# Two key/value groups on the two halves of TensorE's rows: score and maximum jobs as pairs of 64-row matmuls

### What is the reference?

```python
# xn = layernorm(x); Q: 32 heads of 8, K and V: 8 groups of 8, rotary embedding on Q and K
scores = jnp.einsum('bqhd,bkhd->bhqk', Q, K) / math.sqrt(D)
probs = softmax(scores)
out = jnp.einsum('bhqk,bkhd->bqhd', probs, V).reshape(b, s, H * D)
return out @ Wo.T
# feed-forward: 2 shared blocks and 8 experts of 128, top 2 of a softmax router
# return x + attention + feed-forward
```

### What does the change do?

Groups 2p and 2p + 1 share one slot of `q_stack` and `k_stack`: the 51 rows of the even group begin at row 0, those of the odd one at row 64. A job takes two of the four heads of both groups (visit v = 2p + t) where it took four heads of one group, and its two matmuls contract over 51 rows of different halves of the array. They have the same 512 columns, go into the same two banks, and are as many as before. Loads of `q_stack` and `k_stack` are as many and as large, but the first maximum job needs those of two groups. The two tiles, and so the fills of them, are half the size. The rows of `wo` are reordered on the host to match.

```diff
-        q_stack = sb("q_stack", [P, KV, 2, 2, OWN], BF16)
-        k_stack = sb("k_stack", [P, KV, S], BF16)
+        q_stack = sb("q_stack", [P, PAIRS, 2, 2, OWN], BF16)
+        k_stack = sb("k_stack", [P, PAIRS, S], BF16)
...
+            def load_k(p):
                 for half in range(2):
+                    for e in range(2):
+                        to = k_stack[e * SH + MR:e * SH + ROWS_USED, p, half * BLK:(half + 1) * BLK]
+                        sp.dma_start(to.rearrange("r (c s) -> r c s", s=CW),
+                                     rows_of(k_stacks, 2 * p + e, half * BLK // CW, (half + 1) * BLK // CW)
+                                     ).then_inc(k_in[p][half], 16)
...
             def maxima(m):
-                g, u = m // UNITS, m % UNITS
+                v, u = m // UNITS, m % UNITS
+                p, t = v // 2, v % 2
                 qt, kh, a = u // 4, u // 2 % 2, u % 2
                 if u == 0:
-                    pe.wait_ge(q_in[g], 16)
+                    pe.wait_ge(q_in[p], 32)
                 if qt == 0 and a == 0:
-                    pe.wait_ge(k_in[g][kh], 16)
-                for t in range(2):
-                    free_bank(pe, ("max", m), t)
-                    last = nc.tensor.matmul(pb((PLACE["max", m] + t) % RING),
-                                            q_stack[:, g, t, a, qt * P:(qt + 1) * P],
-                                            k_stack[:, g, kh * BLK:(kh + 1) * BLK], start=True, stop=True)
+                    pe.wait_ge(k_in[p][kh], 32)
+                for e in range(2):
+                    rows = slice(e * SH, e * SH + ROWS_USED)
+                    free_bank(pe, ("max", m), e)
+                    last = nc.tensor.matmul(pb((PLACE["max", m] + e) % RING),
+                                            q_stack[rows, p, t, a, qt * P:(qt + 1) * P],
+                                            k_stack[rows, p, kh * BLK:(kh + 1) * BLK], start=True, stop=True)
                 last.then_inc(max_ready, 1)
...
             def scores(i):
...
-                for t in range(2):
-                    free_bank(pe, ("score", i), t)
-                    last = nc.tensor.matmul(pb((PLACE["score", i] + t) % RING), k_stack[:, g, kt * P:(kt + 1) * P],
-                                            q_stack[:, g, t, :, :].rearrange("r a s -> r (a s)"), start=True, stop=True)
+                for e in range(2):
+                    rows = slice(e * SH, e * SH + ROWS_USED)
+                    free_bank(pe, ("score", i), e)
+                    last = nc.tensor.matmul(pb((PLACE["score", i] + e) % RING), k_stack[rows, p, kt * P:(kt + 1) * P],
+                                            q_stack[rows, p, t, :, :].rearrange("r a s -> r (a s)"), start=True, stop=True)
                 last.then_inc(score_ready, 1)
...
             def weigh_values(i):
...
                 for h in range(REP):
-                    a, t = h // 2, h % 2
-                    last = nc.tensor.matmul(pb(COLLECT)[h * VW:(h + 1) * VW, 0:OWN], v_aug[:, g, kt, :],
-                                            probs[:, i % PSLOTS, t * BLK + a * OWN:t * BLK + (a + 1) * OWN],
+                    e = h // 2
+                    last = nc.tensor.matmul(pb(COLLECT)[h * VW:(h + 1) * VW, 0:OWN], v_aug[:, v // 2 * 2 + e, kt, :],
+                                            probs[:, i % PSLOTS, h * OWN:(h + 1) * OWN],
                                             start=(kt == 0), stop=(kt == KT - 1))
```

More of the change, by code:

```diff
@@ L48 @@
 SH = P // 2
+PAIRS = KV // 2
+ROWS_USED = MR + SR
 KT = S // P
@@ L205, in ffn_attention @@
         stored = [sem("q_stored"), sem("k_stored")]
-        q_in = [sem(f"q_in{g}") for g in range(KV)]
-        k_in = [[sem(f"k_in{g}_{half}") for half in range(2)] for g in range(KV)]
+        q_in = [sem(f"q_in{p}") for p in range(PAIRS)]
+        k_in = [[sem(f"k_in{p}_{half}") for half in range(2)] for p in range(PAIRS)]
         vr_ready, v_kept, logits_kept, ident_kept = sem("vr_ready"), sem("v_kept"), sem("logits_kept"), sem("ident_kept")
@@ L301, in rows_of, with load_q @@
                 return by_block[first:last, g * SR:(g + 1) * SR, :].rearrange("c r s -> r c s")
[L303 to L307, removed]
-                for half in range(2):
-                    to = k_stack[MR:MR + SR, g, half * BLK:(half + 1) * BLK].rearrange("r (c s) -> r c s", s=CW)
-                    sp.dma_start(to, rows_of(k_stacks, g, half * BLK // CW, (half + 1) * BLK // CW)
-                                 ).then_inc(k_in[g][half], 16)
+            def load_q(p):
+                for e in range(2):
+                    sp.dma_start(q_stack[e * SH + MR:e * SH + ROWS_USED, p, :, :, :].rearrange("r t a s -> r (t a) s"),
+                                 rows_of(q_stacks, 2 * p + e, 0, REP)).then_inc(q_in[p], 16)
+            def load_k(p):
+                for half in range(2):
+                    for e in range(2):
[3 more added lines that the diff above has]
+                                     ).then_inc(k_in[p][half], 16)
             for part in range(3):
@@ L328, in _ @@
             sp.dma_start(mix[:, :, :], weights_by_expert.unsqueeze(0).to_broadcast((P, EXP, OWN))).then_inc(mix_in, 16)
-            for g in range(2, KV):
-                load_q(g)
-                load_k(g)
+            for p in range(2, PAIRS):
+                load_q(p)
+                load_k(p)
             sp.dma_start(w_dn[:, :, :], wdn).then_inc(w_dn_in, 16)
@@ L536, in keep_rows @@
                 for t in range(2):
-                    act.activation(q_stack[0:MR, g, t, :, :].rearrange("m a s -> m (a s)"),
+                    act.activation(q_stack[t * SH:t * SH + MR, g // 2, g % 2, :, :].rearrange("m a s -> m (a s)"),
                                    bank[t * SH:t * SH + MR, :], ACT.Copy).then_inc(rows_kept, 1)
@@ L728, in keep_rows @@
                 for t in range(2):
-                    nc.vector.tensor_copy(q_stack[0:MR, g, t, :, :].rearrange("m a s -> m (a s)"),
+                    nc.vector.tensor_copy(q_stack[t * SH:t * SH + MR, g // 2, g % 2, :, :].rearrange("m a s -> m (a s)"),
                                           bank[t * SH:t * SH + MR, :]).then_inc(rows_kept, 1)
@@ L863, in scores @@
             def scores(i):
-                g, kt = i // KT, i % KT
+                v, kt = i // KT, i % KT
+                p, t = v // 2, v % 2
                 if kt == 0:
-                    pe.wait_ge(rows_kept, reads("turn", g))
-                for t in range(2):
-                    free_bank(pe, ("score", i), t)
-                    last = nc.tensor.matmul(pb((PLACE["score", i] + t) % RING), k_stack[:, g, kt * P:(kt + 1) * P],
-                                            q_stack[:, g, t, :, :].rearrange("r a s -> r (a s)"), start=True, stop=True)
+                    pe.wait_ge(rows_kept, reads("turn", v))
+                for e in range(2):
+                    rows = slice(e * SH, e * SH + ROWS_USED)
+                    free_bank(pe, ("score", i), e)
+                    last = nc.tensor.matmul(pb((PLACE["score", i] + e) % RING), k_stack[rows, p, kt * P:(kt + 1) * P],
+                                            q_stack[rows, p, t, :, :].rearrange("r a s -> r (a s)"), start=True, stop=True)
                 last.then_inc(score_ready, 1)
@@ L891, in weigh_values @@
                     pe.wait_ge(comb_kept, 1)
-                if kt == 0 and g >= 1:
-                    pe.wait_ge(pv_read, g)
+                if kt == 0 and v >= 1:
+                    pe.wait_ge(pv_read, v)
                 pe.wait_ge(score_done, reads("score", i))
                 for h in range(REP):
-                    a, t = h // 2, h % 2
-                    last = nc.tensor.matmul(pb(COLLECT)[h * VW:(h + 1) * VW, 0:OWN], v_aug[:, g, kt, :],
-                                            probs[:, i % PSLOTS, t * BLK + a * OWN:t * BLK + (a + 1) * OWN],
+                    e = h // 2
+                    last = nc.tensor.matmul(pb(COLLECT)[h * VW:(h + 1) * VW, 0:OWN], v_aug[:, v // 2 * 2 + e, kt, :],
+                                            probs[:, i % PSLOTS, h * OWN:(h + 1) * OWN],
                                             start=(kt == 0), stop=(kt == KT - 1))
@@ L956 @@
     wvr = np.concatenate([wv.T, a(L0_ffn_router_w)], 1).reshape(KE, P, -1).transpose(1, 0, 2)
-    wo = a(L0_attn_Wo).T.reshape(KE, P, E).transpose(1, 0, 2)
+    order_o = np.arange(E).reshape(PAIRS, 2, 2, 2, D).transpose(0, 3, 1, 2, 4).reshape(-1)
+    wo = a(L0_attn_Wo).T[order_o].reshape(KE, P, E).transpose(1, 0, 2)
     sg, su, eg, eu = a(L0_ffn_shared_gate), a(L0_ffn_shared_up), a(L0_ffn_w_gate), a(L0_ffn_w_up)
```

### Where does the old version spend its time?

The page is one execution under the profiler, slowest core; times in us unless marked ns, Lnnn a source line. Parts: engine busy times, 40 slices in busy tenths (PEclk is TensorE's granted clock), DMA queues, the critical chain, the costliest instruction groups (busy, mean ns, idle before and its releaser), DMA issues.

```text
span 161.7 us, 2836 instructions; the slowest of 8 cores (160.6 to 161.7 us)
## 1 busy us (share of the span) xinstructions
PE 144.9 (90%) x1090; PEld 67.8 (42%) x1090; DVE 121.8 (75%) x168; ACT 98.1 (61%) x154; POOL 64.8 (40%) x83
## 2 busy tenths in 40 slices
PE   6629899545999799999999999999999999999993
PEld 2217689424778223333323233332332322322992
DVE  1897799899699997887878778788788775360652
ACT  3107582440353967876886976977876887898000
POOL 8950392898103999607406505604702002000000
PEclk9965999995599999999999999999999999999999
DMA  5899652540049994000010000002000000011002
GB/s 122 238 265 312 224 167 93 159 73 0 4 136 225 152 245 188 4 32 0 0 35 1 0 32 4 0 32 65 4 32 0 0 14 25 0 36 49 32 20 67
DMA packets 10974, 12.50 MB, mean 77 GB/s; under 512 B 1216, under 2 KB 8912, under 8 KB 10704
## 3 DMA queue, kind: packets, MB, share of 16 engines
q1 hardware_dynamic: 10960, 12.31, 28.3%
HBM read 9.41 MB, written 2.89 MB: 76 GB/s over the span
## 4 chain that ended last, share of the span: by engine, by line
PE 76%; DVE 14%; ACT 4%; DMA 2%; issue 2%; ACTq 0%
PE psum L897 22%; PE psum L869 21%; PE psum L847 17%; PE psum L881 5%; PE psum L920 5%; PE psum L790 2%; DMA res<-x 2%; DVE xn L610 2%; DVE parts L652 1%; ACT xnT L469 1%; PE psum L858 1%; PE psum L780 1%; DVE w_gu_high L619 1%; DVE rope_b L647 1%; DVE rank L670 1%
## 5 line engine op out<-in xcount | busy, mean ns | idle before, releaser
L714 DVE TENSOR_REDUCE unit_max<-psum 128x2 f32<-128x1024 f32 (+1 forms) x73 | 78.1, 1091 | 17.2 <-PE psum L847 16.4
L545 ACT ACTIVATE probs<-psum 128x1024 f32<-128x1024 f32 (+1 forms) x75 | 66.1, 898 | 19.3 <-PE psum L869 17.0
L847 PE MATMUL psum<-k_stack,q_stack 128*128 128x512 bf16 x128 | 38.9, 391 | 4.2 <-DVE gu L683 4.0
L897 PE MATMUL psum<-probs,v_aug 128*32 128x256 f32 x512 | 40.7, 391 | 0.2 <-ACT probs L545 0.2
L869 PE MATMUL psum<-q_stack,k_stack 128*128 128x512 bf16 x128 | 39.1, 384 | 1.0 <-ACT gu L528 0.6
L397 POOL CAST neg_parts<-neg_max 128x8 bf16<-128x8 f32 x8 | 1.8, 219 | 56.0 <-DVE neg_max L721 56.0
L897 PEld LDWEIGHTS psum<-probs,v_aug 128*32 128x32 f32 x512 | 10.2, 108 | 26.1 <-issue 20.4
L847 PEld LDWEIGHTS psum<-k_stack,q_stack 128*128 128x128 bf16 x128 | 12.1, 99 | 18.9 <-DVE gu L683 4.8
L869 PEld LDWEIGHTS psum<-q_stack,k_stack 128*128 128x128 bf16 x128 | 7.5, 97 | 27.4 <-issue 21.8
L386 POOL TENSOR_TENSOR w_gu_low<-gu,w_gu_high 128x512 fp32r<-128x512 f32 x10 | 13.7, 1399 | 4.0 <-DVE w_gu_high L619 4.0
L881 PE MATMUL psum<-x_high,w_gu_high 128*128 128x256 f32 x40 | 12.9, 322 | 1.9 <-POOL w_gu_low L386 1.9
(11 more groups left out here) (93 smaller groups left out, 146.3 us busy)
## 6 DMA issues: line engine op xcount, KB each, us to landing
gu<-wgu SPq DMA_DIRECT2D x10, 256.0 KB, 8.0
w_dn<-wdn SPq DMA_DIRECT2D x1, 1280.0 KB, 9.3
res<-x SPq DMA_DIRECT2D x4, 256.0 KB, 5.2
xn<-weights_by_expert SPq DMA_DIRECT2D x1, 1024.0 KB, 7.4
heads_out<-heads SPq DMA_DIRECT2D x8, 128.0 KB, 1.7
q_stack<-q_stacks SPq DMA_DIRECT2D x8, 96.0 KB, 6.6
k_stack<-k_stacks SPq DMA_DIRECT2D x16, 48.0 KB, 6.5
q_stacks<-parts SPq DMA_DIRECT2D x1, 384.0 KB, 3.4
```

What stands on the lines that cost most here:

```text
L545: act.activation(probs[:, i % PSLOTS, part * BLK:(part + n) * BLK], psum[:, bank:bank + n, :].rearrange("p b n -> p (b n)"), ACT.Exp, scal ...
L714: nc.vector.tensor_reduce(unit_max[:, g % 2, a * OT + qt, part:part + n, kh], psum[:, bank:bank + n, :], AX.X, ALU.max).then_inc(max_done, 1)
L847: last = nc.tensor.matmul(pb((PLACE["max", m] + t) % RING), q_stack[:, g, t, a, qt * P:(qt + 1) * P], k_stack[:, g, kh * BLK:(kh + 1) * BL ...
L897: last = nc.tensor.matmul(pb(COLLECT)[h * VW:(h + 1) * VW, 0:OWN], v_aug[:, g, kt, :], probs[:, i % PSLOTS, t * BLK + a * OWN:t * BLK + (a ...
```

### How long did it take before?

| | before |
|---|---|
| median of 3 runs | 163.86 us (163.2 to 163.9) |
| the profiled execution | 163.53 us |
| its span, slowest core | 161.7 us (cores 160.6 to 161.7) |
| PE busy | 144.9 us (90%) |
| DVE busy | 121.8 us (75%) |
| ACT busy | 98.1 us (61%) |
| POOL busy | 64.8 us (40%) |
| granted clock of TensorE, by core | 0.958 to 0.968 |

### What happened to the run time?

New time over old: 0.912, so faster.

The changed kernel takes 149.25 us (median of 10 runs, 148.85 to 149.98), the kernel before 163.83 us (10 runs, 163.2 to 164.17): ratio 0.912, 95% interval 0.910 to 0.914, or 14.6 us less.

A forecast was written before the change was run, and what follows sets the result against it. TensorE was taken to bound the steps, then VectorE after the change; 12.0 us from 52 steps, with 0.5 us gained at the end and 0.5 us lost to loads, gave 163.9 - 12.0 = 151.9 us; predicted 152.0 us, range 147.5 to 159.

The forecast's parts named there:

- its largest term: The 52 steps with a maximum job: each 0.23 us shorter, 1.33 us instead of 1.56, 12.0 us in all.
- two smaller ones: Last 12 steps give perhaps 0.5 us; the first maximum job's wait for twice the loads loses 0.5 us.
- TensorE bounds the steps: In the kernel before, TensorE is 76% of the chain, always busy from 110 to 120 us, 1.54 us a step.
- a side-by-side pair costs 0.22 us: A job's two matmuls on different rows cost about 0.22 us, up to 0.32 us if the second trails.
- TensorE's step falls to 1.0 to 1.2 us: With pairs side by side, TensorE's time for one step falls from 1.54 us to between 1.0 and 1.2 us.
- VectorE sets the pace at 1.28 us: In the changed steps VectorE becomes the limit: 0.82 x 1.56 = 1.28 us, with its share of the turn.
- ScalarE and the ring of banks add a little: ScalarE at 1.20 us and seven banks, four used per step, tie the engines: 1.33 us a step estimated.
- The last 12 steps give 0.5 us: In the last 12 of 64 steps ScalarE is nearly as long as TensorE, so they give perhaps 0.5 us.
- The first maximum job waits for twice the loads: Before the steps, busy VectorE (9.48 us from 30 to 40 us) hides most of this wait: 0.5 us lost.
- The strongest way to no gain: TensorE's clock falls to the lower level for about half the steps, 2.2 us each there: about 175 us; slower: 0.08.
- The idle fifth: TensorE will idle for a fifth of each step, which could lower its granted clock.

### Why was the prediction right, and where it was not?

The main cause of the measured outcome, 163.83 us to 149.25 us, is that the two 512-column matmuls of a job run side by side on the two halves of the array. A pair that took 0.44 us of TensorE's time takes 0.23 us; eight steps take 10.57 us in place of 12.53 us, and the 52 steps that have a maximum job 67.9 us in place of 80.2 us on a core that kept its clock. At the lower clock level, a pair takes 0.40 us on different halves and 0.83 us when both of its matmuls are put on the same 51 rows, and at full clock the records of a pair on the same 51 rows span 0.60 us, as with 128 rows, and not 0.39 us; so the gain is not that of a shorter contraction. The Trainium skill ("TensorE: Matmul & The Clock Gate", Part 3, "The mechanism") says that matmuls on different row groups overlap almost wholly; the trace agrees, 0.39 us for a pair against a median of 386 ns for one.

The prediction, 152.0 us with a range of 147.5 to 159, held, but its largest term was right by two errors that cancel, two smaller ones were off, and one was missing. Point by point, on core 4 before and after:

- **TensorE bounds the steps, a side-by-side pair costs 0.22 us, or up to 0.32 us if the second trails, and TensorE's step falls to 1.0 to 1.2 us.** Right: 0.23 us for a pair, and the shortest steps take 1.11 us.
- **Then VectorE sets the pace at 1.28 us, ScalarE and the ring of banks add a little, 1.33 us a step, 12.0 us over 52 steps.** The number was right: 10.57 / 8 = 1.32 us, and 12.3 us gained. What it was made of was not, so part of the hit is luck. VectorE's share was too large: it is busy for 48.08 us in 40 steps, 1.20 us a step and not 1.28 us. What the other engines add was too small: VectorE idles for 0.12 us a step where 0.05 us was allowed. Most of that idle time, 4.4 of 4.8 us, lies in ten waits, two in every eight steps, at the two long ones. Six steps take 1.19 us; the one with the turn takes 1.54 us; and one behind it takes 1.85 us, because ScalarE spends 1.18 us on copying the turned maxima, its exponentials come late, and the maximum's matmul waits for their bank. The prediction had spread the turn evenly over the steps. That stall came with the change: the 1.85 us step took 1.54 us before.

  In the six other steps VectorE hardly waits, which fits VectorE as their pace; whether it or the ring of banks sets it wasn't run. Ahead of the maximum's matmuls TensorE itself idles for only 1.9 us between 66 and 120 us; another 9.0 us is waiting of its weight loads, while other matmuls run. With the score pairs put back on one set of rows, a core at full clock took 11.33 us for eight steps: a little over half of the 0.21 us added to a step went into slack, and TensorE set the six short steps again, at 1.32 us.
- **The last 12 steps give 0.5 us, as ScalarE is nearly as long as TensorE.** This size was off: 2.1 us, 13.6 to 11.5 us. One exponential lasts 1.02 us, but back to back they start 0.90 us apart, as each overlaps with the next; ScalarE is then busy for 8.66 of 8.71 us (124.43 to 133.14 us) and sets the pace of these steps, 0.89 us for most of them where 1.11 us was needed before. Core 4, after:

```profile
129.31 1.02 ACT L550 ACTIVATE probs<-psum 128x1024 f32<-128x1024 f32 x1
...
130.22 1.03 ACT L550 ACTIVATE probs<-psum 128x1024 f32<-128x1024 f32 x1
...
131.12 1.04 ACT L550 ACTIVATE probs<-psum 128x1024 f32<-128x1024 f32 x1
```

- **The first maximum job waits for twice the loads, 0.5 us lost.** Not seen: up to the first score matmul the kernel is 1.8 us faster, not slower. On core 4 the first maximum matmul does wait 1.60 us for a load of `k_stack`, but the next one waits 2.80 us for VectorE's work on the feed-forward, so the load is hidden, as the prediction said of most of it.
- **Missing: the fills.** Two tiles are half the size, and so are the fills that GpSimd runs first. Before, the fill of `q_stack` held VectorE's first normalisation for 3.36 us. With the fills alone put back to their old size the kernel took 151.13 us, so they are worth 1.9 us of the 14.6 us.
- **The strongest way to no gain is that the clock falls as TensorE idles for a fifth of each step.** The fall was real but short. On the slowest core, behind a stretch with TensorE busy for 2.50 of 4 us, the clock was at its lower level for about 7 us, with steps of 1.98 us, and that core needed 2.7 us more for its 52 steps than the one that did not fall. Its span was 2.0 us longer, 147.6 for 145.6 us, and the slowest core sets the time; so this took back about half of the 4.1 us by which the other core's gain, 16.1 us, exceeded the 12.0 us of the forecast. It fell at the start of the steps, behind the feed-forward jobs. The idle fifth that was to bring it about is not in the profile, where TensorE is busy for 52.07 of 54 us from 66 us on, and there the clock is at 1.00.

Put together, on core 4: 1.8 + 12.3 + 2.1 - 0.1 (the stretch behind the last scores is that much longer) = 16.1 us, the difference of the spans 161.7 and 145.6 us. The slowest core had 14.1 us of it.

### What carries over to other kernels?

Two matmuls of few contracted rows that lie one behind the other can be given different halves of the array and different banks: the second is then almost free, and what is gained is the distance to the next engine, here 0.24 us a step of the 0.42 us that TensorE saved. Look at the steps one by one and not at their mean: a job that comes once in eight steps and hid behind TensorE before, here the copy of the turned maxima, can become the longest wait. Read an engine's throughput from the distance between starts of instructions that stand back to back, and not from the length of one. Look also at what a smaller tile does to the memsets ahead of everything: what they hold up is seen in an operation that takes 3.36 us where its equal takes 0.41 us once the memset is over.

### What did the runs show of the hardware?

- **The clock depends on more than TensorE's busy time.** With all pairs, or the score pairs alone, on rows 0 to 50, TensorE was busy for 20.00 of 20 us and the granted clock stayed at 0.50 until the steps were over, in the traces of cores that had lost it. By their spans, 29 of the 32 cores in four executions of the first kernel took this course (238.0 to 246.7 us), and 26 of 32 of the second (214.6 to 217.2 us). With the pairs on both halves, a core that had fallen to 0.50 came back within about 7 us. With its pairs one behind the other on all 128 rows, the kernel before was at 1.00 with TensorE busy for 10.00 of 10 us, but its traced slowest core had not fallen in its steps, so it doesn't show whether it would have come back. The first kernel took 244.23 us, the second 218.99 us, and cores of the second that kept the clock in the steps 151.0 to 153.3 us. In the second, the same program on the same chip took both courses side by side. The Trainium skill ("TensorE: Matmul & The Clock Gate", Part 1, "What's actually happening") has the clock released by how busy the engine has been; of the course with both halves at work this agrees, while in these two kernels the busy time in the rows was full and the clock stayed low, and the measurement decides. What it is that makes the difference was not isolated: the two kernels differ from the change in the rows that work, in that the matmuls don't overlap, and in that one group's products are computed twice.
- **The change loses the clock too, but not for long.** It was at 0.50 for about 7 us on its slowest core, and no run of it took the long course (148.85 to 149.98 us in 10 runs). Whether it ever could isn't shown.
- **GpSimd's memset holds a VectorE tensor_scalar to its end.** It lasted 3.36 us beside a memset of 3.51 us, on each of 8 cores, and ended 0.14 us behind it; on three cores where it began after the memset it took 0.41 us.
